# Two PSUM bank pairs for FFN gate/up, down two steps behind, four buffers for split weights

### Which function is being tuned?

```python
xn = layernorm(x)
q, k, v = (einsum('bpd,hde->bphe', xn, W) + b for W, b in ((W_Q, b_Q), (W_K, b_K), (W_V, b_V)))
scores = where(causal, einsum('bqhe,bkhe->bhqk', q, k) / sqrt(128), -1e5)
z = einsum('bkhe,bhqk->bqhe', v, softmax(scores))
s = einsum('bqhe,hed->bqd', z, W_O) + b_O
g = (xn @ gate_w.T) * gate_s
u = (xn @ up_w.T) * up_s
ffn = ((silu(g) * u) @ down_w.T) * down_s
out = x + s * silu(ffn)
```

### What does the change do?

Gate and up of chunks 1 to 3 go to banks 0 and 1 in even steps and to banks 2 and 3 in odd ones. In these chunks the down product of step m-2 (before: m-1) follows gate and up of step m, so a chunk's last two down products fall into the first two steps of the next chunk, and VectorE's scaling and ScalarE's SiLU of a finished chunk move from step 0 to step 1. ScalarE writes a slot of `HT` only once the down product that read it has been counted in `ht_read`. Split weights of the FFN stage go through four buffers; the two new ones are the memory of Q and K. In attention the raw loads are issued after the unit's transposes. ScalarE's and VectorE's row splits of step 1 move to step 0.

```diff
-OUT_OF = [n % 2 if n < FFN_SPLITS else (n - FFN_SPLITS) % 3 if n < THREE_ROWS else (n - THREE_ROWS) % 4
+OUT_OF = [(0, 4, 1, 5)[n % 4] if n < FFN_SPLITS else (n - FFN_SPLITS) % 3 if n < THREE_ROWS else (n - THREE_ROWS) % 4
...
-        W_OUT = [w_out[:, 0:1024], w_out[:, 1024:2048], down_rows[:].bitcast(F16), b_o_rows[:].bitcast(F16)]
+        W_OUT = [w_out[:, 0:1024], w_out[:, 1024:2048], down_rows[:].bitcast(F16), b_o_rows[:].bitcast(F16),
+                 q_hi_lo[:], k_hi_lo[:]]
...
-        GATE, UP, XB, DOWN = bank[0], bank[1], bank[2:4], bank[4:8]
+        GATE, UP, XB, DOWN = [bank[0], bank[2]], [bank[1], bank[3]], bank[2:4], bank[4:8]
...
-                        sp.wait_ge(gate_mm, MT * c + 7)
+                        sp.wait_ge(gate_mm, MT * c + 8)
                         load_qk(0)
...
                 if LAG < u <= LAST_SLOT_UNIT + 1:
-                    weight_traffic(UNIT_SLOTS + u - 1)
+                    store_slot(UNIT_SLOTS + u - 1)
                 transpose_probs(u)
+                if LAG < u <= LAST_SLOT_UNIT + 1:
+                    load_slot(UNIT_SLOTS + u - 1)
...
+                    elif t == TT - 1:
+                        mm.then_inc(ht_read, 1)
...
+            def later_step(c, m, par, before, exact):
+
+                n = MT * c + m
+                free = n if isinstance(m, int) and m == 0 else n - 1
+                if isinstance(m, int) and m == 0:
+                    pe.wait_ge(rows_turned, ROW_TURNS * (2 * c - 1))
+                pe.wait_ge(gate_silu, free)
+                project_ffn(GATE[par], 0, c, m, exact).then_inc(gate_mm, 1)
+                pe.wait_ge(hidden_ok, free)
+                project_ffn(UP[par], 1, c, m, exact).then_inc(up_mm, 1)
+                if before is not None:
+                    first, final = (isinstance(before[1], int) and before[1] == v for v in (0, MT - 1))
+                    pe.wait_ge(ht_lo, n - 1)
+                    down(*before, range(TT), first, final, exact)
+
+            def chunk(c, exact):
+
+                later_step(c, 1, 1, (c - 1, MT - 1, 2), exact)
+                later_step(c, 2, 0, (c, 0, 0), exact)
+                later_step(c, 3, 1, (c, 1, 1), exact)
+                with pe.Fori(2, 5) as i:
                     for par in range(2):
-                        step(c, 2 * i + par, par, (c, 2 * i + par - 1, 1 - par), exact, split_weights)
...
+                        later_step(c, 2 * i + par, par, (c, 2 * i + par - 2, par), exact)
+                later_step(c, MT - 1, 0, (c, MT - 3, 0), exact)
...
             def attention_begins(exact):
 
+                pe.wait_ge(ht_lo, MT * B - 1)
+                down(B - 1, MT - 2, 1, range(TT), False, False, exact)
+                pe.wait_ge(gate_silu, MT * B - 1)
+                pe.wait_ge(hidden_ok, MT * B - 1)
...
                 act.wait_ge(hidden_ok, n + 1)
+                if c > 0 and m < MT - 1:
+                    act.wait_ge(ht_read, (MT - 1) * c + m - 1)
                 nc.scalar.activation(HT[0][:, slot], hidden, ACT.Copy).then_inc(ht_hi, 1)
...
-                step(c, m, 2 if m == MT - 1 else m % 2, down_of=c - 1 if m == 0 else None, amid=weights)
+                step(c, m, 2 if m == MT - 1 else m % 2, down_of=c - 1 if m == 1 else None, amid=weights)
...
-                if m in (1, 2):
-                    split_rows(2 * c - 1, (0, 1) if m == 1 else (2, 3))
+                if m in (0, 2):
+                    split_rows(2 * c - 1, (0, 1) if m == 0 else (2, 3))
```

More of the change, by code:

```diff
@@ L229, in build @@
         FFN_IN = [part.rearrange("p (w n) -> p w n", w=3) for part in (ffn_in[:, :3 * 512], ffn_in[:, 3 * 512:], third)]
-        Q = [sb(f"Q_{n}", [P, S], F16) for n in ("hi", "lo")]
-        K = [sb(f"K_{n}", [P, S], F16) for n in ("hi", "lo")]
+        q_hi_lo = sb("Q", [P, 2 * S], F16)
+        k_hi_lo = sb("K", [P, 2 * S], F16)
+        Q = [q_hi_lo[:, part * S:(part + 1) * S] for part in (0, 1)]
+        K = [k_hi_lo[:, part * S:(part + 1) * S] for part in (0, 1)]
         w_in = sb("w_in", [P, 4, 512], F32)
@@ L326, in build @@
         ht_lo = sem("ht_lo")
+        ht_read = sem("ht_read")
         down_mm = sem("down_mm")
@@ L335, in build @@
         w_lo = sem("w_lo")
-        w_stored = [sem(f"w_stored{i}") for i in range(4)]
+        w_stored = [sem(f"w_stored{i}") for i in range(6)]
         qk_loaded = sem("qk_loaded")
@@ L478, in store_w, with store_slot, load_slot @@
                 sp.dma_start(split_to(g, j, e), split_from(g, j, e)).then_inc(w_stored[OUT_OF[n]], 16)
-            def weight_traffic(slot):
+            def store_slot(slot):
                 g, i = divmod(slot, SLOTS)
                 j, splits = SLOT_SPLITS[i]
-                if slot >= FFN_SLOTS:
-                    for e in splits:
-                        store_w(g, j, e)
+                for e in splits:
+                    store_w(g, j, e)
+            def load_slot(slot):
+                g, i = divmod(slot, SLOTS)
+                j, splits = SLOT_SPLITS[i]
                 if i in SLOT_LOADS:
@@ L494, in wait_stored @@
             def wait_stored(splits):
-                for b in range(4):
+                for b in range(6):
                     if b in OUT_OF[:splits]:
@@ L552, in _ @@
                     if slot < FFN_SLOTS:
-                        weight_traffic(slot)
+                        load_slot(slot)
                     if m == 2:
@@ L774, in down, with step @@
                         mm.then_inc(down_mm, 1)
-            def step(c, m, slot, before, exact, split_weights=False, before_up=None, after_up=None):
+                    elif t == TT - 1:
+                        mm.then_inc(ht_read, 1)
+            def step(c, m, before, exact, split_weights=False, before_up=None, after_up=None):
                 n = MT * c + m
@@ L781, in step @@
                     pe.wait_ge(fw_lo, 3 * m + 3)
-                if isinstance(m, int) and m == 0:
-                    pe.wait_ge(rows_turned, ROW_TURNS * (2 * c - 1))
                 pe.wait_ge(gate_silu, n)
-                project_ffn(GATE, 0, c, m, exact).then_inc(gate_mm, 1)
+                project_ffn(GATE[0], 0, c, m, exact).then_inc(gate_mm, 1)
                 if before_up:
@@ L788, in step @@
                 pe.wait_ge(hidden_ok, n)
-                project_ffn(UP, 1, c, m, exact).then_inc(up_mm, 1)
+                project_ffn(UP[0], 1, c, m, exact).then_inc(up_mm, 1)
                 if after_up:
@@ L793, in step @@
                 down(*before, range(TT), first, final, exact)
-            def steps(c, lo, hi, exact, split_weights=False):
-                with pe.Fori(lo // 2, hi // 2) as i:
+            def later_step(c, m, par, before, exact):
[11 more added lines that the diff above has]
+                    down(*before, range(TT), first, final, exact)
@@ L797, in steps @@
+            def chunk(c, exact):
[3 more added lines that the diff above has]
+                with pe.Fori(2, 5) as i:
                     for par in range(2):
-                        step(c, 2 * i + par, par, (c, 2 * i + par - 1, 1 - par), exact, split_weights)
-            def begin_chunk(c, exact):
-                step(c - 1, MT - 1, 2, (c - 1, MT - 2, 1), exact)
-                step(c, 0, 0, (c - 1, MT - 1, 2), exact)
+                        later_step(c, 2 * i + par, par, (c, 2 * i + par - 2, par), exact)
+                later_step(c, MT - 1, 0, (c, MT - 3, 0), exact)
@@ L805, in later_chunks @@
             def later_chunks(exact):
-                begin_chunk(1, exact)
+                step(0, MT - 1, (0, MT - 2, 1), exact)
+                later_step(1, 0, 0, None, exact)
                 with pe.Fori(1, B - 1) as c:
[L809 to L814, removed]
+                    chunk(c, exact)
+                    later_step(c + 1, 0, 0, (c, MT - 2, 1), exact)
@@ L816, in attention_begins @@
+                chunk(B - 1, exact)
             def attention_begins(exact):
+                pe.wait_ge(ht_lo, MT * B - 1)
+                down(B - 1, MT - 2, 1, range(TT), False, False, exact)
+                pe.wait_ge(gate_silu, MT * B - 1)
+                pe.wait_ge(hidden_ok, MT * B - 1)
                 pe.wait_ge(qk_loaded, 16)
@@ L842, in _ @@
                 pe.wait_ge(xt_hi, 3 + pair)
-                project_ffn(GATE, 0, 0, 0, False, ks, pair == 0, False, ((0, 0), (1, 0)))
+                project_ffn(GATE[0], 0, 0, 0, False, ks, pair == 0, False, ((0, 0), (1, 0)))
                 pe.wait_ge(xt_lo, 3 + pair)
-                mm = project_ffn(GATE, 0, 0, 0, False, ks, False, pair == 1, ((0, 1),))
+                mm = project_ffn(GATE[0], 0, 0, 0, False, ks, False, pair == 1, ((0, 1),))
             mm.then_inc(gate_mm, 1)
             pe.wait_ge(fw_lo, 2)
-            project_ffn(UP, 1, 0, 0, False).then_inc(up_mm, 1)
+            project_ffn(UP[0], 1, 0, 0, False).then_inc(up_mm, 1)
             def check(m):
@@ L858, in check @@
                                  start=True, stop=True).then_inc(lo_mm, 1)
```

(17 more changed lines are left out.)

### Where does the old version spend its time?

The page is one execution under the profiler, slowest core; times in us unless marked ns, Lnnn a source line. Parts: engine busy times, 40 slices in busy tenths (PEclk is TensorE's granted clock), DMA queues, the critical chain, the costliest instruction groups (busy, mean ns, idle before and its releaser), DMA issues.

```text
span 1084.3 us, 21479 instructions
## 1 busy us (share of the span) xinstructions
PE 1063.6 (98%) x7484; PEld 709.1 (65%) x7484; DVE 799.5 (74%) x2012; ACT 740.2 (68%) x1833; POOL 185.6 (17%) x179
## 2 busy tenths in 40 slices
PE   6999999999999999999999999999999999999998
PEld 3444444446777777677777777777777777777764
DVE  7777777786777777777777777777777777776776
ACT  6856566656677777767787777777766666666662
POOL 1000202010001121222312212232000001144434
PEclk9999999999999999999999999999999999999999
DMA  7435667687778879778896897869667667868766
GB/s 276 143 77 169 161 198 199 173 254 200 174 195 212 191 174 250 178 190 209 217 238 164 221 228 163 224 181 259 158 132 201 140 148 181 230 174 221 223 164 171
DMA packets 318676, 207.66 MB, mean 192 GB/s; under 512 B 251888, under 2 KB 284912, under 8 KB 318064
## 3 DMA queue, kind: packets, MB, share of 16 engines
q1 hardware_dynamic: 295872, 179.51, 67.1%
q10 hardware_dynamic: 19344, 15.86, 4.5%
q0 software_dynamic: 3360, 11.01, 2.8%
HBM read 109.87 MB, written 34.60 MB: 133 GB/s over the span
## 4 chain that ended last, share of the span: by engine, by line
PE 89%; ACT 4%; DVE 3%; DMA 2%; issue 1%; POOL 0%; SPq 0%; DVEq 0%; ACTq 0%
PE bank L744 79%; PE bank L935 9%; ACT arena L1320 1%; DMA split_v<-w_out 1%; ACT arena L1334 1%; DMA arena<-arena 1%; POOL arena L631 0%; DMA arena<-x_dram 0%; DMA split_o<-w_out 0%; PE bank L758 0%; DVE arena L1415 0%; SPq L573 0%; DVE w_out L1431 0%; ACT w_out L1153 0%; DVE bank L1718 0%
## 5 line engine op out<-in xcount | busy, mean ns | idle before, releaser
L744 PE MATMUL bank<-XT,arena 128*128 128x256 f16 (+2 forms) x1872 | 311.8, 314 | 1.4 <-DVE arena L1534 0.7
L744 PE MATMUL bank<-arena 128*128 128x512 f16 (+2 forms) x1136 | 269.3, 377 | 0.6 <-DVE arena L1539 0.4
L744 PEld LDWEIGHTS bank<-XT,arena 128*128 128x128 f16 (+1 forms) x1872 | 179.9, 98 | 111.0 <-issue 5.7
L1320 ACT ACTIVATE arena<-bank,neg_max 128x512 f32<-128x512 f32 (+3 forms) x256 | 133.0, 525 | 130.8 <-DVE neg_max L1718 130.8
L744 PE MATMUL bank<-ST,arena 128*128 128x256 f16 x1536 | 200.0, 273 | 1.7 <-DVE arena L1655 0.8
L744 PEld LDWEIGHTS bank<-arena 128*128 128x128 f16 x1136 | 110.8, 98 | 107.1 <-issue 1.3
L744 PEld LDWEIGHTS bank<-ST,arena 128*128 128x128 f16 x1536 | 148.5, 98 | 24.8 <-ACT arena L1275 3.4
L1718 DVE CUSTOM_DVE_ANT_0 bank<-bank,mask 128x512 f32<-128x512 f32 (+3 forms) x256 | 118.2, 517 | 31.5 <-PE bank L744 31.3
L1735 DVE SCALAR_TENSOR_TENSOR arena<-arena,inv_sum 128x512 f16<-128x512 f32 (+3 forms) x256 | 126.2, 555 | 6.6 <-ACT arena L1334 4.2
L1334 ACT ACTIVATE arena<-arena,inv_sum 128x512 f16<-128x512 f32 (+3 forms) x256 | 122.7, 556 | 0.0
L935 PE MATMUL bank<-arena,V 128*128 128x512 f16 x756 | 113.4, 299 | 1.7 <-DMA arena<-arena 1.2
(11 more groups left out here) (132 smaller groups left out, 1535.0 us busy)
## 6 DMA issues: line engine op xcount, KB each, us to landing
arena<-split_qk SPq DMA_DIRECT2D x64, 896.0 KB, 5.4
w_in<-attn_w_dram SPq DMA_DIRECT2D x64, 256.0 KB, 4.3
split_qk<-w_out ACTq DMA_DIRECT2D x28, 256.0 KB, 3.8
arena<-ffn_w_dram SPq DMA_DIRECT2D x8, 768.0 KB, 4.6
arena<-x_dram SPq DMA_DIRECT2D x20, 256.0 KB, 4.4
split_qk<-w_out SPq DMA_DIRECT2D x18, 256.0 KB, 5.0
parked_silu<-arena ACTq DMA_DIRECT2D x4, 1024.0 KB, 4.3
arena<-split_o SPq DMA_DIRECT2D x4, 1024.0 KB, 6.7
```

The costliest lines, as they stand in the source:

```text
L744: mm = nc.tensor.matmul(out, stationary(a, k), moving(b, k), start=first and n == 0 and i == 0, stop=last and n == len(tiles) - 1 and i == ...
L1320: e = nc.scalar.activation(probs[:, at:at + width], SC[b_][:, col:col + width], ACT.Exp, bias=neg_max[:, i:i + 1], scale=-1.0, accum_out=r ...
```

### How long did it take before?

| | us |
|---|---|
| median of 3 runs (1084.76 to 1087.21) | 1086.27 |
| the profiled execution | 1086.55 |
| its span | 1084.3 |
| TensorE matmul busy | 1063.6 (98%) |
| VectorE busy | 799.5 (74%) |
| ScalarE busy | 740.2 (68%) |
| GpSimd busy | 185.6 (17%) |

### What happened to the run time?

New time over old: 0.9967, so close to no change.

The changed kernel takes 1082.27 us (median of 15 runs, 1081.54 to 1084.0) against 1086.0 us for the kernel before (15 runs, 1084.06 to 1088.89): a ratio of 0.9967, 95% interval 0.9959 to 0.9975, or 3.7 us.

A forecast was written before the change was run, and what follows sets the result against it. The prediction took TensorE as the bound, busy in 1063.6 of 1084.3 us, so only its idle time could be won: 1086.3 - 2.0 (FFN) - 1.0 (attention) = 1083.3, given as 1083.2 us, range 1080.8 to 1086.4.

The forecast's parts named there:

- 2.0 us in the FFN: Later FFN chunks: two steps of 6.43 and 5.96 us, 1.25 and 0.78 us too long, were expected to lose that excess.
- 1.0 us in attention: Attention: TensorE's two waits for transposed probabilities, 1.2 us in all, should shorten with raw loads behind the transposes; 1.0 us counted.
- The term: Later FFN chunks: the expected gain of 2.0 us from TensorE's waits behind the split weights.
- two long steps: Later FFN chunks: steps of 6.43 and 5.96 us where a step takes 5.18 us; 2.0 us too long together.
- The step that failed: FFN: two bank pairs and a later down product were to give the split weights' chain 5.18 us more to hide in.
- the chain of stores: FFN: ScalarE can't overwrite one of two split-weight buffers until its store has landed, 4.38 us in one link.
- That the loads would not come too late for ScalarE: Attention: raw loads land later, but their data is scaled a unit later, so ScalarE should not notice.
- The feared slowdown: FFN chunk starts: VectorE's four scalings, 2.48 us, wholly exposed three times, 7.4 us, hence 1090.7 us; chance of slower 0.08.

### Why was the prediction right in its time, and where it failed?

The change won 3.7 us (1086.0 to 1082.27 us); 1083.2 us had been forecast, from 2.0 us in the FFN and 1.0 us in attention. Four buffers for the split weights made the gain in the FFN, and the raw loads moved behind the transposes that in attention; the two bank pairs and the later down product made none that shows.

**The cause in the FFN is the four buffers.** The forecast was that ScalarE, which cannot overwrite one of two buffers until its store has landed, runs late and makes SiLU, hidden and TensorE late. That held: with four buffers alone, put into the kernel before, every wait of TensorE in FFN chunks 1 to 3 was gone and the kernel took 1083.98 us against 1085.77 us, 1.8 us less. The stretch from chunk 0's last steps to the first matmuls of attention fell from 181.90 to 179.58 us, 2.32 us. The term was slightly too small by the traces: it counted two long steps, 2.0 us, and left out 0.29 us at a chunk's start.

**The step that failed: "Two bank pairs, and a down product two steps behind, give the chain one more step, 5.18 us, to hide in."** The kernel before with four buffers and the moved loads, but one bank pair and the down product one step behind, took 1082.05 us against 1084.9 us for the kernel before on the same chip; the same stretch was 179.58 us, in the changed kernel as in this one. So the second pair and the later down product have no share in the FFN gain; at the start of attention the changed kernel's trace is even about 0.2 us longer. Nor can they stand in for the buffers: the changed kernel with two buffers took 1092.97 us, 7.2 us more than before. The argument took the chain of stores for a fixed delay, which one more step of slack would cover. In steps in which ScalarE splits two parts of the weights it is a limit on its pace: with two buffers three such steps took it, from one SiLU to the next, 6.12, 5.85 and 5.71 us in the kernel before and 7.14, 5.67 and 5.56 us in the changed one, and in the kernel before with four buffers 5.18 us each, TensorE's own pace. Given more slack, ScalarE fell further behind, waiting 27.1 us for stores against 15.9 us before, and TensorE paid at the starts of chunks 2 and 3, by waits of 1.82 and 3.35 us, since step 0 takes the bank pair that step 10 has just used and has no slack. When the slack was also given to the chunk starts, by alternating the banks through them, TensorE waited elsewhere and the kernel still took 1090.75 us, 5.85 us more than before on its chip. GpSimd's scaling and two slow stores stand on ScalarE's chain too, and the change also moved row splits and a SiLU to other steps; how the 7.2 us divide among these stays open.

**In attention the load order was the cause, as forecast, and its size is what varies.** Put alone into the kernel before, the loads behind the transposes gave 1084.65 us against 1085.77 us, 1.1 us less, where 1.0 us had been counted; between the traces of before and after it is 1.51 us, in one unit of the 64, number 13. With the loads ahead, the issue of that unit's two transposes took 7.15 us before, 6.67 us with four buffers alone and 5.38 us in the changed kernel with its loads put back ahead; the first two made TensorE wait, by 1.17 and 0.68 us, the last did not. With the loads behind, TensorE waited there in none of five traces. Whether the order still matters in the changed kernel is open: with the loads put back ahead it took 1083.07 us, which its scatter does not tell from 1082.27 us. The Trainium skill, DMA: Bandwidth & Descriptors, section Queues, rings and completion order, says that each DMA engine consumes the descriptors of a ring in order. By that a transpose stands behind the loads issued ahead of it on the same queue, and the trace agrees: 4.34 us of issue with the loads behind against 7.15 us with them ahead. That the loads would not come too late for ScalarE held as well: between 285 and 800 us of the changed kernel's trace no engine that prepares weights waited for one.

**The feared slowdown**, VectorE's four scalings, 2.48 us together, exposed at three chunk starts for 7.4 us, did not come: the changed kernel has no wait there, and gate and up of the step in between, 3.62 us, are longer than the scalings, as the forecast had said.

The two gains add up: 1.8 us from the buffers alone and 1.1 us from the loads alone make 2.9 us, and both together gave 1084.9 - 1082.05 = 2.85 us on their chip. The 3.7 us of the whole change lie 0.9 us above that, which the intervals of the two ratios (0.9959 to 0.9975, and 0.996 to 0.9982) do not separate. The time was right although a step was wrong: the forecast credited three edits with the FFN gain, and one made it, while its 2.0 us were read off the waits themselves, which any edit that was enough would take away.

### What carries over to other kernels?

Where an engine waits for a buffer's store to land, ask whether its pace or a single delay is the limit. Here two more buffers brought ScalarE back to TensorE's pace, while the deeper pipeline without them let it fall further behind, in a kernel 7.2 us slower than before. On a queue that carries both latency-critical transfers and bulk loads, issue the critical ones first. Here the wait came in two of three traces with the loads ahead, so such a gain is taken from many runs and not from one trace. Where several edits come together, run the kernel before with each alone.

### What did the runs show of the hardware that was not expected?

The same code of the start, up to chunk 0's last steps, ended anywhere from 66.27 to 68.81 us in eight profiles, 2.5 us apart, more than either gain; a difference between two single traces should be taken between two marks inside them. And the 256 KB stores that stood on the chain of the changed kernel with two buffers for 2.29 to 5.09 us took 6.84 and 6.98 us in two places. With the kernel before and its loads behind one took 7.44 us, and TensorE waited only 0.28 us behind it.
